# Window scores of a transformer block as 64-row, 32-column tiles, two head groups at a time

**Trace summary.** The page is one execution under the profiler, slowest core; times in us unless marked ns, Lnnn a source line. Parts: engine busy times, 40 slices in busy tenths (PEclk is TensorE's granted clock), DMA queues, the critical chain, the costliest instruction groups (busy, mean ns, idle before and its releaser), DMA issues. The chain is left out here.

```text
span 634.3 us, 14049 instructions; the slowest of 8 cores (625.3 to 634.3 us)
## 1 busy us (share of the span) xinstructions
PE 585.4 (92%) x5182; PEld 453.4 (71%) x5182; DVE 448.9 (71%) x904; ACT 371.9 (59%) x730; POOL 329.7 (52%) x314
## 2 busy tenths in 40 slices
PE   7999998976999999999999899999999999999785
PEld 6666675764777877878778687787877878777663
DVE  4778746559876877769777687686976769778512
ACT  3777757544755747666485473766747666484602
POOL 2630000037885744797457675488744797456200
PEclk9999999997999999999999799999999999999967
DMA  8300000043121152311703105322062311304000
GB/s 200 105 1 1 2 2 0 2 171 103 50 84 35 28 170 109 97 40 34 238 38 101 30 13 141 152 70 66 23 179 104 89 48 34 101 4 127 5 1 17
DMA packets 33059, 44.62 MB, mean 70 GB/s; under 512 B 5344, under 2 KB 31968, under 8 KB 32224
## 3 DMA queue, kind: packets, MB, share of 16 engines
q1 hardware_dynamic: 19168, 31.13, 17.1%
q10 hardware_dynamic: 13824, 12.59, 6.0%
HBM read 18.27 MB, written 0.26 MB: 29 GB/s over the span
## 5 line engine op out<-in xcount | busy, mean ns | idle before, releaser
L1164 POOL TENSOR_TENSOR f_sqs<-f_sq 128x256 f32<-128x256 f32 x96 | 78.6, 823 | 150.8 <-ACT f_sq L1288 149.5
L1174 POOL TENSOR_TENSOR f_rot<-f_up,f_vp 128x512 f32<-128x512 f32 x96 | 130.3, 1367 | 19.2 <-DVE f_laid_k L1521 18.8
L1882 PE MATMUL f_plast<-t_y_t,t_w_vo 128*128 128x256 f32 x384 | 93.1, 388 | 0.8 <-ACT t_y_t L1336 0.8
L1181 POOL TENSOR_TENSOR f_prob<-f_prob,f_rden 128x512 f32<-128x512 f32 x48 | 52.5, 1096 | 71.6 <-DVE f_rden L1543 71.2
L1510 DVE TENSOR_TENSOR f_up<-f_pqk,t_straight 128x512 f32<-128x512 f32 x96 | 65.6, 684 | 27.2 <-ACT f_sq L1288 14.5
L1882 PEld LDWEIGHTS f_plast<-t_y_t,t_w_vo 128*128 128x128 f32 x384 | 74.6, 195 | 12.3 <-ACT t_y_t L1336 1.7
L1288 ACT ACTIVATE f_sq<-f_pqk 128x512 f32<-128x512 f32 x96 | 57.1, 596 | 38.9 <-PE f_pqk L1741 35.0
L1511 DVE TENSOR_TENSOR f_vp<-f_pqk,t_crossed 128x512 f32<-128x512 f32 x96 | 65.1, 678 | 0.0
L1739 PE MATMUL f_pqk<-f_xs_hi,t_wqk_hi 128*128 128x256 f32 x192 | 63.8, 332 | 1.2 <-DVE f_vp L1511 1.2
L1783 PE MATMUL f_plast<-f_sqs,t_head_ones 128*128 128x256 f32 x192 | 57.6, 390 | 2.9 <-POOL f_sqs L1164 2.9
L1322 ACT ACTIVATE f_prob<-f_pscore 128x512 f32<-128x512 f32 x48 | 28.8, 600 | 50.7 <-PE f_pscore L1835 50.4
(11 more groups left out here) (199 smaller groups left out, 1235.3 us busy)
## 6 DMA issues: line engine op xcount, KB each, us to landing
t_raw<-w_layers SPq DMA_DIRECT2D x6, 2632.0 KB, 10.2
t_k_pairs<-f_laid_k SPq DMA_DIRECT2D x192, 64.0 KB, 2.1
t_q_pairs<-f_laid_q ACTq DMA_DIRECT2D x96, 128.0 KB, 2.2
a_w<-w_attn SPq DMA_DIRECT2D x1, 576.0 KB, 4.6
t_trig<-consts SPq DMA_DIRECT2D x1, 512.0 KB, 5.8
a_x<-x SPq DMA_DIRECT2D x2, 128.0 KB, 3.3
out<-stream SPq DMA_DIRECT2D x1, 256.0 KB, 2.4
a_w<-w_attn SPq DMA_DIRECT2D x1, 196.0 KB, 3.6
```

The lines of the kernel that those rows point to most:

```text
L1164: nc.gpsimd.tensor_tensor(out=sqs[:, m % 2], in0=sq[:, m % 2, 0], in1=sq[:, m % 2, 1], op=ALU.add)\
L1174: nc.gpsimd.tensor_tensor(out=rot[:, k % 3], in0=up[:, m % 2], in1=vp[:, m % 2, ::-1, :], op=ALU.add).then_inc(rotated, 1)
L1882: last = nc.tensor.matmul(p_att, w_vo[:, layer_of(it) % 2, head, :], y_t[:, head, :], start=(head == 0), stop=(head == HEADS - 1))
```

**Starting point.**

- Time before, median of 3 runs: 639.67 us (634.45 to 715.56)
- The profiled execution's own time: 636.04 us
- Its span, slowest of 8 cores: 634.3 us (cores 625.3 to 634.3)
- Mean granted TensorE clock of the cores: 0.975 to 0.989
- PE busy: 585.4 us, 92%
- PEld (weight loads, beside PE) busy: 453.4 us, 71%
- VectorE (DVE) busy: 448.9 us, 71%
- ScalarE (ACT) busy: 371.9 us, 59%
- GpSimd (POOL) busy: 329.7 us, 52%

**Reference program.**

```python
x = attn_layer(shift_tokens(x), Wqkv, q_scale, k_scale, Wo) + x
x = ffn_layer(shift_tokens(x), ...) + x

def local_attention(q, k, v):                # q, k normalised, scaled, rotated
    bq = q.reshape(b, h, nw, w, d)           # nw = 8 windows, w = 32, d = 64
    bk2, bv2 = look(bk), look(bv)            # the window before and the own one: 64 keys
    sim = einsum('bhwie,bhwje->bhwij', bq, bk2) * 8.0
    sim = where((i < j) | (i > j + w) | (j is padding), -max, sim)
    return einsum('bhwij,bhwje->bhwie', softmax(sim), bv2)
```

**Change tried.** Keys are kept once, without zeros. A product covers 64 rows (one head) and 32 query columns, with 64 moving columns in place of 128; the two heads of the two row halves write to the two banks. `scores` now does two groups in one call, so both banks must be free, and it is called twice an item in place of four times. To keep the order of heads that `mix` expects, the value and output weights are arranged anew on the host. Only the part of the key tile ahead of the first window is zeroed, and the keys of a group come by two DMAs in place of four.

```diff
@@ -62,10 +62,10 @@
         part = wqkv[:, :, third * INNER:(third + 1) * INNER].reshape(DEPTH, DIM, QUADS, 2, 2, 2, 32)
         w[:, :, W_QK[0] + t * INNER:W_QK[0] + (t + 1) * INNER] = \
             part.transpose(0, 1, 2, 5, 4, 6, 3).reshape(DEPTH, DIM, INNER)
-    wv = wqkv[:, :, 2 * INNER:].reshape(DEPTH, DIM, 8, P)
-    w[:, :, W_V[0]:W_V[1]] = wv.transpose(0, 3, 2, 1).reshape(DEPTH, P, INNER)
-    wo = np.asarray(inp["L0_ffn_Wo"]).reshape(DEPTH, 8, P, DIM)
-    w[:, :, W_O[0]:W_O[1]] = wo.transpose(0, 2, 1, 3).reshape(DEPTH, P, INNER)
+    wv = wqkv[:, :, 2 * INNER:].reshape(DEPTH, DIM, 2, 2, 2, 2, DIM_HEAD)
+    w[:, :, W_V[0]:W_V[1]] = wv.transpose(0, 4, 6, 2, 5, 3, 1).reshape(DEPTH, P, INNER)
+    wo = np.asarray(inp["L0_ffn_Wo"]).reshape(DEPTH, 2, 2, 2, 2, DIM_HEAD, DIM)
+    w[:, :, W_O[0]:W_O[1]] = wo.transpose(0, 3, 5, 1, 4, 2, 6).reshape(DEPTH, P, INNER)
     for half in range(2):
         at = W_1[0] + half * 3 * P
         w[:, :, at:at + DIM_INNER] = np.asarray(inp["L0_ffn_W1"])[:, :, half * DIM_INNER:(half + 1) * DIM_INNER]
@@ -164,7 +164,7 @@
         self.straight = sb("straight", [P, 2, 2, 2, T])
         self.crossed = sb("crossed", [P, 2, 2, 2, T])
 
-        self.k_pairs = sb("k_pairs", [P, QUADS, 2, 2, WINDOW + T])
+        self.k_pairs = sb("k_pairs", [P, QUADS, 2, WINDOW + T])
         self.q_pairs = sb("q_pairs", [P, QUADS, 2, T])
         self.xw = sb("xw", [P, 2, T // WINDOW + 2, P])
 
@@ -431,7 +431,7 @@
 
             pool.wait_ge(ones_set, 2)
             pool.wait_ge(operands, 4)
-            nc.gpsimd.memset(t_layer.k_pairs[:], 0.0).then_inc(t_layer.pads_set, 1)
+            nc.gpsimd.memset(t_layer.k_pairs[:, :, :, 0:WINDOW], 0.0).then_inc(t_layer.pads_set, 1)
 
             pool.wait_ge(t_layer.consts_in, 16 * 4)
             nc.gpsimd.tensor_copy(t_layer.mask[:].rearrange("p a k -> p (a k)"), mask32[:])
@@ -1007,7 +1007,7 @@
     PAIRS_OF_WINDOWS = WINDOWS // 2
     KEYS = 2 * WINDOW
     MOST_INVERSE = 1e12
-    PAIRING = 16 * (4 + 2)
+    PAIRING = 16 * (2 + 2)
 
     with ExitStack() as ctx:
         def sb(name, shape, dt=F32):
@@ -1118,12 +1118,10 @@
 
                 src_k = laid_k[:, j % 2]
                 if n:
-                    sp.wait_ge(scored, QUADS * (n - 1) + j + 1)
+                    sp.wait_ge(scored, 2 * (n - 1) + j // 2 + 1)
                 sp.wait_ge(laid, PROJ * n + 2 * j + 1)
                 for ab in range(2):
-                    for h in range(2):
-                        sp.dma_start(k_pairs[64 * h + ab:64 * h + 64:2, j, :, h, WINDOW:], src_k[64 * h:64 * h + 64, ab])\
-                            .then_inc(paired[j], 16)
+                    sp.dma_start(k_pairs[ab:P:2, j, :, WINDOW:], src_k[:, ab]).then_inc(paired[j], 16)
 
             def load_weights(layer):
 
@@ -1274,7 +1272,7 @@
 
                 src_q = laid_q[:, j % 2]
                 if n:
-                    act.wait_ge(scored, QUADS * (n - 1) + j + 1)
+                    act.wait_ge(scored, 2 * (n - 1) + j // 2 + 1)
                 act.wait_ge(laid, PROJ * n + 2 * j + 2)
                 for ab in range(2):
                     nc.scalar.dma_start(q_pairs[ab:P:2, j], src_q[:, ab]).then_inc(paired[j], 16)
@@ -1525,7 +1523,7 @@
             def highest(it, u):
 
                 k = QUADS * it + u
-                dve.wait_ge(scored, k + 1)
+                dve.wait_ge(scored, 2 * it + u // 2 + 1)
                 if k >= 2:
 
                     dve.wait_ge(shifted, k - 1)
@@ -1805,28 +1803,36 @@
                 pe.wait_ge(logged, QUADS * SEQS * layer)
                 sum_bias(nc, tiles, p_norm)
 
-            def scores(it, j):
-
-                pe.wait_ge(paired[j], PAIRING * (it + 1))
-                if j >= 2:
-                    pe.wait_ge(exped, QUADS * it + j - 1)
+            def scores(it, g):
+
+
+
+                for j in (2 * g, 2 * g + 1):
+                    pe.wait_ge(paired[j], PAIRING * (it + 1))
+                if g:
+                    pe.wait_ge(exped, QUADS * it + 2)
                 elif it:
-
-                    pe.wait_ge(mixed_v if j else mixed_a, PAIRS_OF_WINDOWS * it)
-                for first in range(2):
-                    to = slice(4 * KEYS * first, 4 * KEYS * (first + 1))
-                    nc.tensor.matmul(p_score[:, j % 2, to].rearrange("p (c k) -> p c k", k=KEYS), ident_b[:],
-                                     mask[:, first, :].unsqueeze(1).broadcast_to([P, 4, KEYS]), start=first == 0, stop=True,
-                                     skip_group_check=True)
+                    pe.wait_ge(mixed_a, PAIRS_OF_WINDOWS * it)
+                    pe.wait_ge(mixed_v, PAIRS_OF_WINDOWS * it)
+                for h in range(2):
+                    for first in range(2):
+                        to = slice(4 * KEYS * first, 4 * KEYS * (first + 1))
+                        nc.tensor.matmul(p_score[:, h, to].rearrange("p (c k) -> p c k", k=KEYS), ident_b[:],
+                                         mask[:, first, :].unsqueeze(1).broadcast_to([P, 4, KEYS]), start=first == 0, stop=True,
+                                         skip_group_check=True)
                 for half in range(2):
-                    for pair in range(2):
-                        to = slice(2 * KEYS * (2 * half + pair), 2 * KEYS * (2 * half + pair + 1))
-                        for c in range(4):
-                            at = WINDOW * (4 * half + c)
-                            last = nc.tensor.matmul(
-                                p_score[32 * c:32 * c + 32, j % 2, to].rearrange("p (h k) -> p h k", h=2),
-                                q_pairs[:, j, pair, at:at + WINDOW], k_pairs[:, j, pair, :, at:at + KEYS],
-                                start=False, stop=True, skip_group_check=True)
+                    for quad in range(2):
+                        for pair in range(2):
+                            to = KEYS * (4 * half + 2 * quad + pair)
+                            for c in range(4):
+                                at = WINDOW * (4 * half + c)
+                                for h in range(2):
+                                    rows = slice(64 * h, 64 * h + 64)
+                                    last = nc.tensor.matmul(
+                                        p_score[32 * c:32 * c + 32, h, to:to + KEYS],
+                                        q_pairs[rows, 2 * g + quad, pair, at:at + WINDOW],
+                                        k_pairs[rows, 2 * g + quad, pair, at:at + KEYS],
+                                        start=False, stop=True, skip_group_check=True)
                 last.then_inc(scored, 1)
 
             def shift(it, u):
@@ -1920,13 +1926,11 @@
             turn_last_tokens()
             pe.wait_ge(last_x_set, 1)
             scores(0, 0)
-            scores(0, 1)
             shift(0, 0)
             project(1, 0)
             shift(0, 1)
-            scores(0, 2)
             project(1, 1)
-            scores(0, 3)
+            scores(0, 1)
             turn_probs(0, 0)
             shift(0, 2)
             sum_squares(1, 0)
@@ -1970,7 +1974,6 @@
                 attends, feeds, makes = it < ITEMS, it > 0, n < ITEMS
                 if attends:
                     scores(it, 0)
-                    scores(it, 1)
                 if feeds:
 
                     if attends:
@@ -1984,14 +1987,13 @@
                     multiply_next_weights(layer_of(n), 1)
                 if attends:
                     shift(it, 1)
-                    scores(it, 2)
                 if feeds:
                     pe.wait_ge(csq, b + 1)
                     nc.tensor.matmul(p_var, mean_w[:], xsq, start=True, stop=True).then_inc(vared, 1)
                 if attends:
+                    scores(it, 1)
                     turn_probs(it, 0)
                     shift(it, 2)
-                    scores(it, 3)
                 if feeds:
                     hidden(b, 0)
                 if attends:
```

**Outcome.** Run time went up by 6.8%.

The changed kernel takes 681.71 us (median of 4 runs, 677.53 to 685.24), beside 640.17 us before: 1.068 times the time before, 95% interval 1.058 to 1.078. The change is slower by about 42 us. The ratio leaves out the one run of the kernel before (715.56 us) that fell into a second, slower state of the chip. The profiled execution took 681.04 us; its slowest core, whose rows follow, spans 679.3 us, and the eight cores lie between 651.1 and 679.3 us (before: 625.3 to 634.3). The mean granted TensorE clock of the cores is 0.944 to 0.976.

A forecast was written before the change was run, and what follows sets the result against it. TensorE, busy 92% of the span, was taken as the bound. With pair cost likeliest unchanged, 6 us saved at entries, 6 us back for bare steps and perhaps 3 us saved at transposes gave 634 us, range 612 to 664.

The forecast's parts named there:

- 6 us saved at entries into the narrow tiles: 24 of 48 entries into the narrow tiles and exits from them vanish, each some 0.2 to 0.3 us: 6 us saved.
- 6 us back for steps that nothing hides: First maximum without a second scoring to hide behind, second pair waiting for both exponentials: 0.5 us a step of 12.
- 3 us saved at the transposes: The last groups are scored earlier, which may save 3 us of TensorE's waits at the transposes.
- TensorE sets the pace: Where the change acts, TensorE bounds the kernel: busy 92% of the span, with short waits.
- The price of the pairs of a weight load and a matmul: Scoring, 64 pairs a group: 20 us saved if columns set the pace, nothing if loads do, 40 us more at 26 ns.
- 26 ns a pair: Strongest way to slower: scoring pairs keep 26 ns, 1.67 us a group, about 675 us; slower by over 2% given 0.27.
- the 20 us that columns alone would have given: If moving columns alone set the scoring pace, a group falls from about 0.83 to 0.42 us, 20 us over 48 groups.
- Copies of keys and zeroing are off the path: Changes to the key copies and the zeroing were taken not to affect the time.

**Why the prediction was wrong.**

The prediction was no change: 634 us, with a range of 612 to 664 us. The kernel came to 681.71 us. The main cause is the order of the scorings that two banks in one call force: joining the last two scorings alone, in the old kernel with the old tiles, took 664.26 us beside 638.11, all of 26 us. The second cause, 17 us, is the next layer's weight load, which now went ahead of the last queries: held until the last queries had landed, the changed kernel took 664.49 us in place of 681.71. Together that is 43 us, beside some 42 measured, and the narrow tiles themselves neither add nor save time on balance: with the load held, the changed kernel is level with the old tiles in its order (664.49 and 664.31 us). The prediction's own smaller terms (6 us saved at entries into the narrow tiles, 6 us back for steps that nothing hides, 3 us saved at the transposes) add up to 3 us less than before, 637 us from the median of 639.67 or 633 us from the profiled 636.04; its 634 us lies between.

- That TensorE sets the pace was right. But the sum was made of its busy time, and that stayed where it was (587.1 us beside 585.4 on the slowest cores); what grew were its waits.
- The price of the pairs of a weight load and a matmul was the term on which most of the range was spent, and 26 ns a pair was named as the strongest way to a slower kernel, with a time of 675 us. The time came near that, but by chance: the pairs did not cause it. 128 pairs, those of two groups, took 1.51 us, one 237 ns, so they followed each other at (1510 - 237) / 127 = 10 ns. Two groups take 1.51 us in place of 1.95 with the old tiles in the same order, so the eight narrow tiles do run side by side, and 24 calls gain 24 x 0.44 = 11 us, about half of the 20 us that columns alone would have given. The Trainium skill, "TensorE: Matmul & The Clock Gate", section "Back-to-back issue gap", gives about 60 cycles (25 ns) as the gap of an isolated matmul of 64 columns or fewer. That figure does not carry over to these eight tiles: the trace shows 10 ns a pair, weight loads included.
- That gain did not reach the time: the narrow tiles with the load held (664.49 us) are level with the old tiles in the same order (664.31 us). In the profiles, the slowest core of the former is busy for 14 us less (584.3 us beside 598.7), but has 7.1 us of stalls in front of products for which the profile shows no releaser, and 5.7 us of waits for queries; that of the latter has 0.2 us of such stalls and 1.3 us of waits for keys. In these two executions the narrow tiles are still 6.5 us ahead (657.1 beside 663.6 us), while the medians are level; where the rest goes is not shown. The changed kernel has 17,013 instructions on its slowest core in place of 14,049; whether fetching them causes the stalls was not tried.
- "I estimate 0.5 us a step of 12, 6 us back" is the step of the sum that failed most: it stood for a bare first maximum and for a second pair that waits for both exponentials, and the new order cost 26 us. The bare first maximum was not the trouble. With the first pair alone joined, the kernel took 636.53 us, ratio 0.999 (0.996 to 1.002); TensorE waited 2.9 us more for maxima, and the weight loads of the scores sat idle 3.0 us less, as 12 entries into the narrow tiles were gone. So the entries were sized about right too, at 0.25 us each. The joined last pair is what was mis-sized. Eleven of the twelve items have a stretch from the second shift to the first feed-forward product; on one core, at an equal mean clock (0.984 beside 0.983), they took 63.6 us together in place of 48.4. That is 15 of the 23.6 us by which this core grew (651.0 in place of 627.4); another 3.0 us are longer waits for the probabilities after them, and 1.9 us the first item's wait for keys that are now wanted earlier. What was missed is that each scoring was also the filler behind which another chain ran: the third hid the second exponential, and the fourth hid VectorE's work up to the feed-forward input. Joined, VectorE stood idle for 3.04 us in one item until both scorings were done, and the normalised input, behind the third maximum in its program, came late. On the slowest cores the granted clock is lower besides (0.969 beside 0.975); how much of the 26 us is clock was not measured by itself.
- "The last groups are scored earlier, which may save 3 us of waits at the transposes": no. TensorE's waits for the probabilities on the slowest cores were 8.8 us before, 8.3 after and 11.6 with the old tiles in the new order.
- "Copies of keys and zeroing are off the path" failed outright for the copies. Two copies fewer let the weight load be issued while the last queries were still being sent, and those then landed after up to 11.6 us in place of 2.2; TensorE waited 30.0 us on the slowest core, and its clock was 0.56 for the 10.5 us after such a wait. With four key copies a group again, and nothing held, the changed kernel took 668.82 us. The converse, the load brought forward in the old kernel, took 675.43 us beside 638.49. The Trainium skill says in "DMA: Bandwidth & Descriptors", section "Queues, rings and completion order", that the signal of a copy lands only after every earlier write of its DMA engine, across queues. The trace agrees: in one item the wait for the queries ended at 245.57 us, about a microsecond after the DMA traffic of the load had fallen off. How much of the delay is due to that rule and how much to the DMA engines being shared with the load, no run separates.

**What to carry to other kernels.**

Before two steps are joined, list what each of them hid: in a kernel whose busiest engine waits for almost nothing, a product placed between two links of a chain is worth the length of that link, and a faster product does not pay for its loss. Ask also what stands behind the joined step in another engine's program, as the normalised input stood behind the third maximum on VectorE; moving it ahead was not tried here. Treat the order in which DMAs are issued as part of the schedule: with fewer or shorter issues on one queue, ask which large transfer now starts earlier and whose small copies it stands in front of, and hold the large one by a wait on those copies rather than by luck of 0.8 us. Joining steps can be free on balance, as with the first pair here (ratio 0.999).

**What the runs showed of the hardware.**

- Pairs of weight load and matmul on eight tiles of 64 rows and 32 columns, float32, 64 moving columns, followed each other at 10 ns (128 in 1.51 us); on four tiles of 128 rows with 128 columns at 26 ns (32 in 1.08 us).
- A 128 KB copy issued on ScalarE's queue behind a 2.6 MB load on SyncE's queue landed after up to 13.3 us (one core of the changed kernel), in place of a median of 2.1 to 2.2. The race is close: in one execution one core met it at all four loads, and another at none.
- With the narrow tiles TensorE stalled, for nothing that the profile shows, for 1.5 to 2.1 us inside two of the scorings on every core, and on most cores for up to 4.4 us at a product during the first of the later loads; such stalls are not in the kernel before. The cause was not isolated.
